# Fourth layer's tile attention: half of the weighings of values run on GpSimd, the other half stay on VectorE

## The chip, the cores and the metric

The kernel runs on one core of a Trainium2 chip. The metric is the device time of one execution in microseconds. TensorE (PE in the rows), VectorE (DVE), ScalarE (ACT), GpSimd (POOL) and SyncE (SP, which here only issues DMAs) each work through a queue of their own in order and meet by semaphores.

## The reference

Four layers of a graph network, each a message-passing part followed by a feed-forward part, run over 3125 nodes of width 256 and 50000 edges sorted by destination. The change touches the message passing of the fourth layer, cut to its core:

```python
def _L3_gnn_ref(x, edge_index, edge_attr, Wqkv, bqkv, Wk_rpe, bk_rpe, Wq_rpe, bq_rpe):
    qkv = x @ Wqkv + bqkv
    q = qkv[:, :DH].reshape(n, H, D)              # H = 16 heads, D = 8
    k = qkv[:, DH:2 * DH].reshape(n, H, D)
    v = qkv[:, 2 * DH:].reshape(n, H, DIM // H)   # 16 heads of 16 values
    s, t = (edge_index[0], edge_index[1])
    ke = k[t] + (edge_attr @ Wk_rpe + bk_rpe).reshape(e, H, D)
    qe = q[s] * SCALE + (edge_attr @ Wq_rpe + bq_rpe).reshape(e, H, D)
    compat = jnp.einsum('ehd,ehd->eh', qe, ke)
    attn = _segment_softmax(compat, s, n)
    msg = (v[t] * attn[..., None]).reshape(e, DIM)
    return jax.ops.segment_sum(msg, s, num_segments=n)
```

What moves from one engine to another is part of the product `v[t] * attn`.

## The kernel before

`tile_attention` does the edge work of three layers. For the fourth it is called at L3515 with the kind "attributes", 16 heads and 16 values a head. The edges, sorted by source, lie in 416 tiles of 128; 16 tiles (k = 0 to 15) make a group, so there are 26 groups (n), and two tiles make a pair (u = 0 to 7). Tiles of odd and even groups have buffers of their own (h = n % 2). The order on each engine is written out by hand, and the groups are unrolled.

For a group n:

- GpSimd (L1647 to L1659) gathers for each tile one row an edge, 256 values and 128 key numbers, into `other[h][:, k, :]`. Ahead of tiles 0, 4, 8 and 12 it waits until TensorE has summed the four tiles of group n - 2 that lie in the same places. Group n is thus gathered while group n - 1 is worked on.
- SyncE (L1661 to L1698) issues the small tables of a group: 8 DMAs of flags, 16 of links, 2 of joins, one of `hot_t` and 16 of edge records (`record`, L1691). Those for group n go out once VectorE has finished `top` (L2084) of group n - 2.
- VectorE's loop `score_pairs` (L1996) runs over the pairs. A step u adds the gathered keys (`key_of`, L1912), adds one or two sums of the group before to the node table (`add`, L1951), weighs one pair of the group before (`weigh_pair`, L1965: values times the attention weight of their head, in place, 128 x 512), sums by head the products of step u - 1 (L1923) and multiplies by the query (L1919). A step from 1 to 4 has two `add`. At u = 5 there is a `build` of the one-hot tile (L1892).
- TensorE looks up the queries (`look_unit`, L1767 and L1770) into two buffers in turn, so that unit u + 2 waits for L1919 of step u, and sums tiles 0 to 7 of the group before between the looks (`sums`, L1798).
- After the loop comes a chain in which VectorE and TensorE alternate: TensorE turns the scores (L1837), then turns the records of group n + 1 (`turn_attributes`, L1805, which waits for their DMAs), then sums tiles 8 and 9 of the group before; VectorE scans (L2040, L2045); TensorE takes the ends (L1849) and sums tiles 10 and 11; VectorE scans the line (L2060, L2061); TensorE carries (L1859) and sums tiles 12 to 15; VectorE makes `top` (L2078, L2084), TensorE returns it (L1867), VectorE makes `args` (L2091).
- ScalarE makes the attention weights of the group by an Exp (L1721, `weights_ready`).

At the end VectorE weighs the eight pairs of the last group and adds its sixteen sums.

Of the kernel before, what the change touches and what calls it, by code (L numbers as in the profile page):

```python
# [24 lines left out]
ALU, ACT, AX = mybir.AluOpType, mybir.ActivationFunctionType, mybir.AxisListType  # L25
# [78 lines left out]
def bc(ap, shape):  # L104
    return ap.broadcast_to(list(shape))
# [9 lines left out]
def groups(count, ring, group):  # L115


    for n in range(count):
        group(n // ring, n % ring, n, n >= ring, n == count - 1)
# [20 lines left out]
class Program:  # L140
# [1418 lines left out]
    def tile_attention(self, name, e, kind, heads, dim, table, acc, lookup, size, extra=None):  # L1559
# [9 lines left out]
        nc = self.nc  # L1569
        width, rows_w = heads * dim, table.shape[1]  # L1570
# [3 lines left out]
        cell = width + more * heads  # L1574
# [14 lines left out]
        with stack:  # L1589
# [52 lines left out]
            gathered = [[self.moved_sem(f"{name}_gathered{h}_{u}") for u in range(size // 4)] for h in slots]  # L1642
            flag_dmas = rows_heads + heads + 2
            rows_dmas = 2 if kind == "relation" else 1
            block = stack.enter_context(nc.Block())

            @block.gpsimd  # L1647
            def _(pool):
                def group(i, h, n, warm, last):
                    pool.wait_ge(index_in, n + 1)  # L1650
                    for k in range(size):
                        if warm and k % 4 == 0:
                            pool.wait_ge(summed, size * n - 2 * size + k + 4)
                        if k == 0 or (warm and k % 4 == 0):
                            pool.sem_inc(started, 1)
                        pool.indirect_dma_start(  # L1656
                            other[h][:, k, 0:rows_w], None, table,
                            bass.IndirectOffsetOnAxis(ap=picks[h][:, k:k + 1], axis=0)).then_inc(gathered[h][k // 4], 16)
                groups(count, 2, group)  # L1659

            @block.sync  # L1661
            def _(sp):
# [75 lines left out]
            def _(pe):  # L1738
# [44 lines left out]
                def sums(n, h, some):  # L1783
                    for k in some:
                        if not isinstance(n, int) or size * n + k >= banks:
                            pe.wait_ge(added, size * n + k - banks + 1)
                        if k % 8 == 0:
                            pe.wait_ge(hot_ready, eights * n + k // 8 + 1)
                        if attributes:
                            if k % 2 == 0:  # L1790
                                pe.wait_ge(weighed_pairs, pairs * n + k // 2 + 1)
                        elif not additive:
                            pe.wait_ge(weighed_tiles, heads * (size * n + k + 1))
                        elif k % 4 < 3:
                            pe.wait_ge(weighed_tiles, heads * (size // 4 * 3 * n + k // 4 * 3 + k % 4 + 1))
                        else:
                            pe.wait_ge(weighed_fourths, size // 4 * n + k // 4 + 1)
                        nc.tensor.matmul(sum_ps[k % banks][:], hot[:, k, :], other[h][:, k, 0:cell],  # L1798
                                         start=True, stop=True).then_inc(summed, 1)
# [78 lines left out]
            def _(dve):  # L1878
# [81 lines left out]
                def weigh_pair(n, h, u):  # L1960
                    if u == 0:
                        dve.wait_ge(weights_ready, n + 1)
                    some = slice(2 * u, 2 * u + 2)
                    values_of = other[h][:, some, 0:width].rearrange("p j (h d) -> p j h d", h=heads)
                    tt(values_of, values_of, bc(other[h][:, some, width:cell].unsqueeze(3), (128, 2, heads, dim)),  # L1965
                       ALU.mult).then_inc(weighed_pairs, 1)

                def score_additive(i, h, n, had, last):
                    past = n - 1
# [21 lines left out]
                def score_pairs(i, h, n, had):  # L1991
                    past = n - 1
                    if had:
                        block_of = blocks_of(past, 0)
                    for u in range(pairs):
                        key_made = key_of(i, h, n, u)  # L1996
                        if had and 1 <= u <= 4:
                            add(past, 2 * u - 2, block_of)
                        if had and attributes:
                            weigh_pair(past, 1 - h, u)  # L2000
                        if u > 0:
                            reduced[u - 1] = own.fire(sum_by_head(n, u - 1))
                        times_query(u, key_made)
                        if had and 1 <= u <= 4:
                            add(past, 2 * u - 1, block_of)
                        if u == 5:
                            build(n, 0)
                    dve.wait_ge(flags_in[h], 16 * flag_dmas * (i + 1))
                    if had:
                        mark_last(h)  # L2010
                    own.since(reduced[pairs - 2])
                    sum_by_head(n, pairs - 1).then_inc(scored, 1)
# [96 lines left out]
                    for k in range(3, size, 4):  # L2109
                        weigh_fourth(count - 1, (count - 1) % 2, k)  # L2110
                if attributes:
                    for u in range(pairs):
                        weigh_pair(count - 1, (count - 1) % 2, u)
                for k in range(size):
                    if k % 8 == 0:
# [1545 lines left out]
```

## Time and profile before

| | us |
|---|---|
| median of three runs | 6943.75 |
| lowest and highest | 6938.97 and 6951.7 |
| the profiled execution's own time | 6949.53 |
| its span in the profile | 6947.81 |
| stage of the fourth layer's tile attention, about | 5680 to 6615 |

The views of the profile give the start of an instruction or of a merged run of alike ones in microseconds from the span's start, its duration, engine, line, operation, names and shapes; in square brackets stands for how long the engine was idle just before, and what ended that. A duration can overlap the next start a little, since instructions are pipelined; the distance of two starts is then what an instruction costs its engine. GpSimd's rows of gathers show the making of the descriptors, not the transfer.

### The profile page before, as it was taken

The page shows a single profiled execution, that of the slowest core. Times are in us where ns is not written, and L with a number is a line of the kernel's source. Part 1 is how long each engine was busy: PE and PEld are TensorE (multiplying, and loading weights), DVE is VectorE, ACT ScalarE, POOL GpSimd, SP SyncE. Part 2 cuts the span into 40 slices and gives each one's busy share as a digit, 9 for nine tenths or more (in the row PEclk, how much of TensorE's full clock was granted, in tenths as well). Part 3 has the DMA queues.
Part 4 walks back from the last instruction along what each step waited for, and adds up shares of the span by engine and source line. Part 5 has one row for each costly group of instructions (what it writes and reads, how often), then busy time and mean ns, then how long its engine had stood idle before and what let it go on. Part 6 is the DMA issues. An engine that isn't in the chain of part 4 may idle for free. (4 is left out here: it accounts for less than half of the span.)

```text
span 6947.8 us, 73015 instructions
## 1 busy us (share of the span) xinstructions
PE 4250.8 (61%) x19528; PEld 3203.6 (46%) x19528; DVE 3642.6 (52%) x9098; ACT 1437.5 (21%) x4548; POOL 3186.0 (46%) x2990
## 2 busy tenths in 40 slices
PE   3444466519537763446955878732699237787765
PEld 3443344317424443445743444422588115555554
DVE  7684366721144434662226898954011238888833
ACT  2120255402100011101112545411222000000010
POOL 0481577436547740765723555502675314444400
PEclk9999677659856566558976787865899668888877
DMA  2211444216523320111114656510566334444300
GB/s 75 86 63 61 112 131 129 63 25 206 154 77 103 103 62 5 20 18 33 25 41 137 172 171 178 167 45 19 152 204 200 74 104 111 122 120 122 100 8 27
DMA packets 437422, 664.85 MB, mean 96 GB/s; under 512 B 175509, under 2 KB 308858, under 8 KB 434735
## 3 DMA queue, kind: packets, MB, share of 16 engines
q0 software_dynamic: 153952, 354.45, 19.6%
q1 hardware_dynamic: 262274, 287.63, 13.3%
q10 hardware_dynamic: 20800, 18.09, 0.9%
q8 instruction: 175, 2.87, 0.2%
q14 instruction: 221, 1.81, 0.1%
HBM read 598.14 MB, written 61.67 MB: 95 GB/s over the span
## 5 line engine op out<-in xcount | busy, mean ns | idle before, releaser
L1656 POOL DMA_INDIRECT L3g_edges_other<-L3g_table,L3g_edges_picks x416 | 428.4, 1030 | 576.5 <-PE L3g_edges_sum_ps L1798 271.7
L1656 POOL DMA_INDIRECT L2g_edges_other<-L2g_table,L2g_edges_picks x416 | 418.5, 1006 | 558.1 <-PE L2g_edges_sum_ps L1798 236.4
L1656 POOL DMA_INDIRECT L0g_edges_other<-L0g_other,L0g_edges_picks x416 | 428.1, 1029 | 239.5 <-issue 114.0
L1488 PE MATMUL L1g_edges_sum_ps<-L1g_edges_other,L1g_edges_hot 128*125 128x257 f32 x832 | 384.5, 613 | 195.4 <-DMA L1g_edges_other<-L1g_rows,L1g_edges_picks 115.4
L1464 POOL DMA_INDIRECT L1g_edges_other<-L1g_rows,L1g_edges_picks x416 | 407.4, 979 | 196.0 <-issue 111.2
L1733 ACT ACTIVATE L2g_edges_other<-L2g_edges_other 128x64 f32<-128x64 f32 x1664 | 399.9, 333 | 0.1
L875 POOL DMA_INDIRECT L1f_gat_edges_other<-L1f_gat_other,L1f_gat_edges_record x256 | 251.6, 983 | 309.8 <-DMA L1f_gat_edges_record<-gate_records 228.7
L1488 PEld LDWEIGHTS L1g_edges_sum_ps<-L1g_edges_other,L1g_edges_hot 128*125 128x125 f32 x832 | 220.4, 292 | 358.9 <-DMA L1g_edges_other<-L1g_rows,L1g_edges_picks 212.4
L1522 DVE TENSOR_TENSOR L1g_sums<-L1g_sums,L1g_edges_sum_ps 125x257 f32 x416 | 175.8, 423 | 301.6 <-PE L1g_edges_sum_ps L1488 290.8
L1798 PE MATMUL L2g_edges_sum_ps<-L2g_edges_other,L2g_edges_hot 128*125 128x260 f32 x832 | 320.3, 507 | 20.2 <-DVE all_XT L1951 14.6
L1798 PE MATMUL L0g_edges_sum_ps<-L0g_edges_other,L0g_edges_hot 128*125 128x264 f32 x832 | 293.6, 496 | 54.9 <-DVE all_XT L1951 37.3
L1767 PE MATMUL L3g_edges_look_ps<-L3g_rpe,L3g_edges_attr_t 128*128 128x256 f32 x832 | 304.6, 452 | 23.2 <-DVE L3g_edges_product L1919 22.2
L1733 ACT ACTIVATE L0g_edges_other<-L0g_edges_other 128x64 f32<-128x64 f32 x1248 | 299.2, 333 | 0.1
L576 POOL DMA_INDIRECT src_records<-L1f_experts_src_record,L1f_experts_src_place x204 | 258.7, 1268 | 72.8 <-issue 72.5
L1798 PE MATMUL L3g_edges_sum_ps<-L3g_edges_other,L3g_edges_hot 128*125 128x272 f32 x832 | 285.2, 478 | 6.1 <-DVE L3g_edges_other L1965 4.1
L547 POOL DMA_INDIRECT gate_records<-place_src_gate_pairs,place_src_gate_place x176 | 238.5, 1355 | 59.7 <-issue 56.0
L576 POOL DMA_INDIRECT src_records<-experts_tiles_src_record,_experts_tiles_src_place x196 | 231.9, 1183 | 59.7 <-issue 59.4
L1951 DVE TENSOR_TENSOR all_XT<-all_XT,L0g_edges_sum_ps 125x264 f32 x416 | 178.3, 429 | 127.9 <-PE L0g_edges_sum_ps L1798 95.1
L1798 PEld LDWEIGHTS L0g_edges_sum_ps<-L0g_edges_other,L0g_edges_hot 128*125 128x125 f32 x832 | 174.1, 233 | 151.5 <-DVE all_XT L1951 113.9
L1777 PE MATMUL L2g_edges_look_ps<-all_X,L2g_edges_hot_t 125*128 x832 | 177.9, 297 | 107.2 <-DVE L2g_edges_kinds L1902 60.2
L2978 PE MATMUL L2f_experts_tiles_up<-L2f_experts_tiles_xt,L2f_experts_tiles_w1s 128*128 128x256 f32 x1088 | 241.9, 381 | 2.4 <-DVEq L3073 1.2
L2990 PE MATMUL L2f_experts_tiles_down<-L2f_experts_tiles_w2s,L2f_experts_tiles_hid 128*128 128x256 f32 x1088 | 242.0, 381 | 0.0
(901 smaller groups left out, 10177.6 us busy)
## 6 DMA issues: line engine op xcount, KB each, us to landing
L2f_experts_tiles_w1s<-in_L_ffn_W SPq DMA_DIRECT2D x34, 1024.0 KB
L2f_experts_tiles_w2s<-in_L_ffn_W SPq DMA_DIRECT2D x34, 1024.0 KB
L0f_experts_tiles_w1s<-in_L_ffn_W SPq DMA_DIRECT2D x34, 512.0 KB
L0f_experts_tiles_w2s<-in_L_ffn_W SPq DMA_DIRECT2D x34, 512.0 KB, 4.3
L2g_edges_kinds<-to_dst_types SPq DMA_DIRECT2D x26, 512.0 KB
L0g_edges_hot_t<-to_dst_local_rows SPq DMA_DIRECT2D x13, 1000.0 KB
L2g_edges_hot_t<-to_dst_local_rows SPq DMA_DIRECT2D x26, 500.0 KB
L3g_edges_hot_t<-to_src_local_rows SPq DMA_DIRECT2D x26, 500.0 KB
```

What stands on the lines that cost most here:

```text
L547: pool.indirect_dma_start(self.gate_records, bass.IndirectOffsetOnAxis(ap=place[:, c:c + 1], axis=0), pairs[:, c, :], None).then_inc(self. ...
L576: pool.indirect_dma_start(self.src_records, bass.IndirectOffsetOnAxis(ap=place[:, c:c + 1], axis=0), record[:, c, :], None).then_inc(self. ...
L875: pool.indirect_dma_start(other[h][:, k, :], None, other_table, bass.IndirectOffsetOnAxis(ap=other_index[h](k), axis=0)).then_inc(gathered ...
L1464: pool.indirect_dma_start(other[h][:, k, 0:width], None, table, bass.IndirectOffsetOnAxis(ap=picks[h][:, k:k + 1], axis=0)).then_inc(gathe ...
L1488: nc.tensor.matmul(sum_ps[k % 4][:], hot[h][:, k, :], other[h][:, k, :], start=True, stop=True)\
L1656: pool.indirect_dma_start(other[h][:, k, 0:rows_w], None, table, bass.IndirectOffsetOnAxis(ap=picks[h][:, k:k + 1], axis=0)).then_inc(gath ...
L1733: nc.scalar.activation(other[h][:, k, at_j], other[h][:, k, at_j], ACT.Copy, scale=other[h][:, k, width + j:width + j + 1]).then_inc(weigh ...
L1767: nc.tensor.matmul(to[:, j, :], attr_t[h][:, k // 4, :], extra[:, k % 4, :], start=True, stop=False)
L1798: nc.tensor.matmul(sum_ps[k % banks][:], hot[:, k, :], other[h][:, k, 0:cell], start=True, stop=True).then_inc(summed, 1)
L1951: tt(here, here, sum_ps[k % banks][:].unsqueeze(1), ALU.add).then_inc(added, 1)
L2978: ins = nc.tensor.matmul(up[m % 4][:, 0:SLOTS], w1s[h][:, c, 128 * m:128 * (m + 1)], xt[h][:, c, :], start=(c == 0), stop=(c == KC - 1))
L2990: ins = nc.tensor.matmul(down[k][:, 0:D], hid[h][:, m, 128 * k:128 * (k + 1)], w2s[h][:, m, :], start=(m == 0), stop=(m == hc - 1))
```

## The change

In the fourth layer, pairs 4 to 7 of every group are weighed by GpSimd and no longer by VectorE; pairs 0 to 3 stay. The instruction is the same, issued by a helper `weigh` for both engines. GpSimd weighs those of group n - 2 ahead of its gathers for group n, after a wait for the weights of group n - 2, and those of the last two groups behind all gathers. TensorE's sums of tiles 8 to 15 wait for a new semaphore `late_pairs`. The other two layers that use `tile_attention` keep their instructions.

```diff
--- before.py
+++ after.py
@@ -1642,12 +1642,26 @@
             gathered = [[self.moved_sem(f"{name}_gathered{h}_{u}") for u in range(size // 4)] for h in slots]
             flag_dmas = rows_heads + heads + 2
             rows_dmas = 2 if kind == "relation" else 1
+            late_pairs = r.sem("late_pairs")
             block = stack.enter_context(nc.Block())
+
+            def weigh(engine, h, u):
+                some = slice(2 * u, 2 * u + 2)
+                values_of = other[h][:, some, 0:width].rearrange("p j (h d) -> p j h d", h=heads)
+                return engine.tensor_tensor(values_of, values_of,
+                                            bc(other[h][:, some, width:cell].unsqueeze(3), (128, 2, heads, dim)), ALU.mult)
 
             @block.gpsimd
             def _(pool):
+                def weigh_late(n, h):
+                    pool.wait_ge(weights_ready, n + 1)
+                    for u in range(pairs // 2, pairs):
+                        weigh(nc.gpsimd, h, u).then_inc(late_pairs, 1)
+
                 def group(i, h, n, warm, last):
                     pool.wait_ge(index_in, n + 1)
+                    if attributes and warm:
+                        weigh_late(n - 2, h)
                     for k in range(size):
                         if warm and k % 4 == 0:
                             pool.wait_ge(summed, size * n - 2 * size + k + 4)
@@ -1657,6 +1671,9 @@
                             other[h][:, k, 0:rows_w], None, table,
                             bass.IndirectOffsetOnAxis(ap=picks[h][:, k:k + 1], axis=0)).then_inc(gathered[h][k // 4], 16)
                 groups(count, 2, group)
+                if attributes:
+                    for n in (count - 2, count - 1):
+                        weigh_late(n, n % 2)
 
             @block.sync
             def _(sp):
@@ -1787,8 +1804,10 @@
                         if k % 8 == 0:
                             pe.wait_ge(hot_ready, eights * n + k // 8 + 1)
                         if attributes:
-                            if k % 2 == 0:
-                                pe.wait_ge(weighed_pairs, pairs * n + k // 2 + 1)
+                            if k % 2 == 0 and k < 8:
+                                pe.wait_ge(weighed_pairs, pairs // 2 * n + k // 2 + 1)
+                            elif k % 2 == 0:
+                                pe.wait_ge(late_pairs, pairs // 2 * n + (k - 8) // 2 + 1)
                         elif not additive:
                             pe.wait_ge(weighed_tiles, heads * (size * n + k + 1))
                         elif k % 4 < 3:
@@ -1960,10 +1979,7 @@
                 def weigh_pair(n, h, u):
                     if u == 0:
                         dve.wait_ge(weights_ready, n + 1)
-                    some = slice(2 * u, 2 * u + 2)
-                    values_of = other[h][:, some, 0:width].rearrange("p j (h d) -> p j h d", h=heads)
-                    tt(values_of, values_of, bc(other[h][:, some, width:cell].unsqueeze(3), (128, 2, heads, dim)),
-                       ALU.mult).then_inc(weighed_pairs, 1)
+                    weigh(nc.vector, h, u).then_inc(weighed_pairs, 1)
 
                 def score_additive(i, h, n, had, last):
                     past = n - 1
@@ -1996,7 +2012,7 @@
                         key_made = key_of(i, h, n, u)
                         if had and 1 <= u <= 4:
                             add(past, 2 * u - 2, block_of)
-                        if had and attributes:
+                        if had and attributes and u < pairs // 2:
                             weigh_pair(past, 1 - h, u)
                         if u > 0:
                             reduced[u - 1] = own.fire(sum_by_head(n, u - 1))
@@ -2109,7 +2125,7 @@
                     for k in range(3, size, 4):
                         weigh_fourth(count - 1, (count - 1) % 2, k)
                 if attributes:
-                    for u in range(pairs):
+                    for u in range(pairs // 2):
                         weigh_pair(count - 1, (count - 1) % 2, u)
                 for k in range(size):
                     if k % 8 == 0:
```

On GpSimd, from the gathers of the second group on, with the waits of each row. The names behind "waits" are those of the first use of a reused semaphore, so only the place of a wait is to be read. Before:

```order
L1656 DMA L3g_edges_other<-L3g_table,L3g_edges_picks 128x384 [waits place_src_placed]
L1656 DMA L3g_edges_other<-L3g_table,L3g_edges_picks 128x384 x15
L1656 DMA L3g_edges_other<-L3g_table,L3g_edges_picks 128x384 [waits place_src_placed,dst_find_started]
L1656 DMA L3g_edges_other<-L3g_table,L3g_edges_picks 128x384 x3
L1656 DMA L3g_edges_other<-L3g_table,L3g_edges_picks 128x384 [waits dst_find_started]
```

and the same place now:

```order
L1670 DMA L3g_edges_other<-L3g_table,L3g_edges_picks 128x384 [waits place_src_ranked]
L1670 DMA L3g_edges_other<-L3g_table,L3g_edges_picks 128x384 x15
L1651 TENSOR_TENSOR L3g_edges_other<-L3g_edges_other 128x2x256 [waits L0g_edges_summed,place_src_ranked]
L1651 TENSOR_TENSOR L3g_edges_other<-L3g_edges_other 128x2x256 x3
L1670 DMA L3g_edges_other<-L3g_table,L3g_edges_picks 128x384 [waits dst_find_loaded]
L1670 DMA L3g_edges_other<-L3g_table,L3g_edges_picks 128x384 x3
```

Four weighings stand between the last gather of one group and the first of the next, and take over the wait for the index.

On VectorE, in the loop of a group, from pair 4's weighing to the one-hot tile of step 5. Before:

```order
L1965 TENSOR_TENSOR L3g_edges_other<-L3g_edges_other 128x2x256
L1923 TENSOR_REDUCE L3g_edges_score<-L3g_edges_product 128x2x16
L1919 TENSOR_TENSOR L3g_edges_product<-L3g_edges_product,L3g_edges_look_ps 128x256
L1951 ISA
L1951 TENSOR_TENSOR all_XT<-all_XT,L3g_edges_sum_ps 125x272
L1912 TENSOR_TENSOR L3g_edges_product<-L3g_edges_other,L3g_edges_look_ps 128x256
L1965 TENSOR_TENSOR L3g_edges_other<-L3g_edges_other 128x2x256
L1923 TENSOR_REDUCE L3g_edges_score<-L3g_edges_product 128x2x16
L1919 TENSOR_TENSOR L3g_edges_product<-L3g_edges_product,L3g_edges_look_ps 128x256
L1892 TENSOR_TENSOR L3g_edges_hot<-all_places,L3g_to_src_local 128x1000
```

and the same place now:

```order
L1942 TENSOR_REDUCE L3g_edges_score<-L3g_edges_product 128x2x16
L1938 TENSOR_TENSOR L3g_edges_product<-L3g_edges_product,L3g_edges_look_ps 128x256
L1970 ISA
L1970 TENSOR_TENSOR all_XT<-all_XT,L3g_edges_sum_ps 125x272
L1931 TENSOR_TENSOR L3g_edges_product<-L3g_edges_other,L3g_edges_look_ps 128x256
L1942 TENSOR_REDUCE L3g_edges_score<-L3g_edges_product 128x2x16
L1938 TENSOR_TENSOR L3g_edges_product<-L3g_edges_product,L3g_edges_look_ps 128x256
L1911 TENSOR_TENSOR L3g_edges_hot<-all_places,L3g_to_src_local 128x1000
```

The two weighings are gone from there, and so are those of pairs 6 and 7 behind; the rest keeps its order.

## Rows read from the trace of the kernel before

**Rows 1.** The page, busy time of each engine (share of the span) and instructions
```profile
PE 4250.8 (61%) x19528; PEld 3203.6 (46%) x19528; DVE 3642.6 (52%) x9098; ACT 1437.5 (21%) x4548; POOL 3186.0 (46%) x2990
```

**Rows 2.** Busy time of each engine in 25 periods of the stage, clock, DMA
```profile
5716.00:6570.00 854.00, 679.24 (x3480) 497.46 (x3479) 730.91 (x1749) 37.58 (x99) 401.20 (x388) 0.84 0.44 119
```

**Rows 3.** Groups of VectorE's instructions in that stretch: busy, mean ns, idle before
```profile
L1965 DVE TENSOR_TENSOR L3g_edges_other<-L3g_edges_other 128x512 f32<-128x512 f32 x194 | 132.7, 684 | 0.0
```

**Rows 4.** Timeline of VectorE in the loop of one group
```profile
6122.10 0.68 DVE L1965 TENSOR_TENSOR L3g_edges_other<-L3g_edges_other 128x512 f32<-128x512 f32 x1
...
6124.39 0.68 DVE L1965 TENSOR_TENSOR L3g_edges_other<-L3g_edges_other 128x512 f32<-128x512 f32 x1
...
6130.57 0.41 DVE L1912 TENSOR_TENSOR L3g_edges_product<-L3g_edges_other,L3g_edges_look_ps 128x256 f32<-128x256 f32 x1
6130.90 0.68 DVE L1965 TENSOR_TENSOR L3g_edges_other<-L3g_edges_other 128x512 f32<-128x512 f32 x1
6131.50 0.41 DVE L1923 TENSOR_REDUCE L3g_edges_score<-L3g_edges_product 128x32 f32<-128x256 f32 x1
```

**Rows 5.** Timeline of TensorE in the same group
```profile
6129.67 0.33 PE L1770 MATMUL L3g_edges_look_ps<-all_XH,L3g_edges_hot_t 125*128 x3
...
6137.84 1.06 PE L1805 MATMUL L3g_edges_attr_ps<-all_ident,L3g_edges_record 128*128 128x128 f32 x4
```

**Rows 6.** Timeline of ScalarE and of GpSimd around the same group
```profile
6116.35 0.64 ACT L1721 ACTIVATE L3g_edges_other<-L3g_edges_args 128x256 f32<-128x256 f32 x1 [4.64 <-DVEq L2097]
...
6119.99 1.39 POOL L1656 DMA_INDIRECT L3g_edges_other<-L3g_table,L3g_edges_picks  x1 [0.30 <-issue]
6125.07 0.95 POOL L1656 DMA_INDIRECT L3g_edges_other<-L3g_table,L3g_edges_picks  x1 [3.68 <-issue]
...
6134.48 0.95 POOL L1656 DMA_INDIRECT L3g_edges_other<-L3g_table,L3g_edges_picks  x1 [0.30 <-issue]
6143.53 1.10 POOL L1656 DMA_INDIRECT L3g_edges_other<-L3g_table,L3g_edges_picks  x1 [8.11 <-PE L3g_edges_sum_ps L1798]
```

**Rows 7.** Timeline of SyncE's issues, three groups
```profile
5782.11 12.52 SPq L1691 DMA_DIRECT2D L3g_edges_record<-src_records  x16
...
6113.66 3.57 SPq L1669 DMA_DIRECT2D L3g_edges_flags<-to_src_flags  x8
...
6123.92 10.71 SPq L1691 DMA_DIRECT2D L3g_edges_record<-src_records  x16
...
6193.64 9.70 SPq L1691 DMA_DIRECT2D L3g_edges_record<-src_records  x16
```

**Rows 8.** Timeline of TensorE, the turning of the records after the first and third
```profile
5796.73 1.09 PE L1805 MATMUL L3g_edges_attr_ps<-all_ident,L3g_edges_record 128*128 128x128 f32 x4 [0.47 <-DMA L3g_edges_record<-src_records]
...
6206.63 1.09 PE L1805 MATMUL L3g_edges_attr_ps<-all_ident,L3g_edges_record 128*128 128x128 f32 x4 [0.32 <-DMA L3g_edges_record<-src_records]
```

**Rows 9.** Timelines of GpSimd and VectorE at the kernel's start and in the second layer
```profile
3.92 1.85 POOL L227 CAST all_hi_wide<-all_places 128x2000 bf16<-128x2000 f32 x1
5.71 0.52 POOL L228 CAST all_lo_wide<-all_lo_values 128x400 bf16<-128x400 f32 x1
...
3194.92 9.99 DVE L2729 SCALAR_TENSOR_TENSOR all_X<-L1f_experts_b2s,L1f_gates,all_X 125x256 f32<-125x256 f32 x25 [15.82 <-DMA L1f_experts_b2s<-in_L_ffn_b]
...
3203.47 1.84 POOL L569 COPY L1f_experts_src_record<-L1f_experts_src_ends 125x204 int32<-125x204 int32 x1 [13.67 <-DMA L1f_experts_src_attr<-in_edge_attr]
3205.18 0.53 POOL L570 COPY L1f_experts_src_record<-L1f_experts_src_ends 125x204 int32<-125x204 int32 x1
```

**Rows 10.** Timelines of GpSimd and VectorE, merge step of the second layer
```profile
3110.42 3.13 POOL L2242 IOTA f_gat_edges_merge_number<- 128x3125 f32 x1 [20.44 <-SPq L2214]
...
3110.61 0.66 DVE L2258 TENSOR_TENSOR L1f_gat_edges_merge_diag<-all_ident,L1f_gat_last_state 128x512 f32<-128x512 f32 x1
...
3111.42 2.21 DVE L2260 TENSOR_SCALAR L1f_gat_edges_merge_shut<-all_by_gate_before 128x128 f32<-128x128 f32 x1
```

**Rows 11.** Timeline of VectorE behind the last group
```profile
6598.83 4.91 DVE L1965 TENSOR_TENSOR L3g_edges_other<-L3g_edges_other 128x512 f32<-128x512 f32 x8
```

## The prediction

> **What bounds the kernel now.** I read the busy shares first: VectorE is busy for 52% of the whole span and GpSimd for 46% [rows 1], which says nothing of one stage. In the stage of the change I read the busy time of each engine over 25 periods: 854 us, or 34.2 us a group, in which VectorE is busy for 730.9 us (86%), TensorE for 679.2, GpSimd for 401.2 [rows 2]. VectorE sets the pace of the loop: its weighings never have an idle moment ahead of them [rows 3], and each costs it 0.60 us from its start to the next one's (6130.90 to 6131.50, [rows 4]). GpSimd has room: it stands still from 6121.38 to 6125.07 and from 6135.43 to 6143.53, waiting for sums [rows 6].
>
> A second chain runs beside the loop and is almost as long. SyncE starts a group's DMAs when `top` is made (6113.66) and ends them at 6123.92 + 10.71 = 6134.63 [rows 7]; TensorE needs the last of them at 6137.84 [rows 5], 3.2 us later. In two groups the records were what TensorE waited for, and there that gap was 2.1 us (5782.11 + 12.52 = 5794.63 to 5796.73) and 3.3 us (6203.34 to 6206.63) [rows 7, 8]. So a record lands some 2.3 us after its issue, seldom 3.3. Over the 24 groups after the first two the gap is 3.6 us or more in 15, 3.1 to 3.3 in six, 2.1 to 2.8 in three; what is above 2.3 is room. SyncE's chain starts at `top` and runs through the records back to the next `top`, so a faster VectorE doesn't shorten it.
>
> **VectorE's part.** Four weighings of 0.60 us go from steps 4 to 7, 2.4 us a group. Step 5's key instruction would come 0.60 us earlier, at 6129.97 [rows 4], but its look-up ends at 6130.00 on TensorE [rows 5] and has to be signalled: 0.3 us of waiting is new. The one-hot tile in step 5 (1.2 us of VectorE) gives TensorE time for the next two looks. So 2.1 us remain, all of it on the path, since the turn of the scores waits for this loop's end.
>
> **GpSimd's part.** The trace has no product of two tiles on GpSimd. Its one-input casts took 1.85 us for 2000 columns and 0.52 for 400 [rows 9], so 0.83 us for 1000 and 0.19 fixed: 512 columns with one input would take 0.6 us, and with two inputs read one behind the other 2 x 0.43 + 0.19 = 1.04. The bounds are 0.6 us below and, above, the longest that a small GpSimd instruction took here, 1.84 [rows 9]. I take 1.1, an estimate from the two casts. Four make 4.4 us, and some 5 with the gaps. They start when the last gather of the group before is made (6121.38); the weights are long there (6116.35 + 0.64 = 6116.99) [rows 6], so the new wait costs nothing. Alone they would end at 6126.5, and the next eight gathers, at 6125.07 before, would shift by 1.5 us and end at 6137 in place of 6135.43, in an idle time that lasts to 6143.53 [rows 6]. The sums of tiles 8 and on, which wait for them, begin only behind 6137.84 + 1.06 [rows 5]. Queued behind the new wait are only gathers, which feed VectorE half a period later. All that is hidden; the cover goes only if GpSimd loses more than 6 us a group.
>
> **Two engines reading at once.** The weighings on GpSimd fall on 6121.4 to 6126.5, just where VectorE's own for pairs 1, 2 and 3 start (6122.10, 6124.39 and, one step of 2.29 further, about 6126.7) [rows 4]. What does the trace show of that? A GpSimd copy that normally takes 0.53 us took 1.84 when VectorE was in a run of instructions with two inputs in SBUF: they ended at 3204.91, the copy at 3205.31 [rows 9]. And a VectorE instruction of 128 columns took 2.21 us and ended at 3113.63 with GpSimd's long iota, which ended at 3113.55, while one with two inputs, 0.66 us long, passed beside it unhurt; the iota reads nothing [rows 10]. The bounds for a VectorE weighing that meets one on GpSimd are thus 0 (it passes, as beside the iota) and a wait for the other's end. I take the wait, since the copy, which reads, was held by just such VectorE instructions. Worked through with 1.1 us: GpSimd's first runs to 6122.6 and holds pair 1 for 0.5 us; its second waits for that and runs to 6124.4; pair 2, now due at 6124.9, meets the third, which runs to 6125.6, and waits 0.6 to 0.7; the fourth runs behind it to 6127.4; pair 3 comes at 6127.8, free. VectorE loses 1.1 to 1.3 us a group, I take 1.2. By the same walk a GpSimd time of 1.0 gives 0.7 to 0.9, one of 1.4 up to 2.1, and one of 1.6 again 0.9.
>
> The Trainium skill's page "SBUF — State Buffer", section "Who interferes with whom", has this as a rule: a VectorE instruction with two SBUF inputs and a GpSimd instruction that reads SBUF exclude each other for the whole of an instruction; the held copy agrees (1.84 against 0.53 us). It speaks against this change. Its page "GPSIMD Engine Reference", section 3.1, has 4497 ns for an addition of 2048 columns on GpSimd; an estimate from it is 1.1 to 1.2 us for 512, by which the sum would be about the same or 4 us worse.
>
> **The sum.** VectorE's loop gains 2.1 - 1.2 = 0.9 us a group. In the 15 groups with room enough all of it comes: 13.5 us. In the six with 0.8 to 1.0 us of room I take 0.7, for 4.2; in the three with next to none 0.2, for 0.6. The last group, with no records to turn, gives 0.9. That makes 19. The eight gathers now start about 3 us later (6128 against 6125) and end together with the records or after them; for records that land later by some tenths I take off 3. Behind the last group VectorE's eight weighings (4.91 us, 0.61 each [rows 11]) become four, which saves 2.4, while GpSimd's four run at the same moment and can hold each of them; between -2 and +2, taken as 0. The result is -16 us. From the profiled execution's own 6949.5 us that gives 6933.5; this execution lies 5.8 us above the median of the three runs, and from the median, 6943.75, it gives 6928, the forecast.
>
> **Rivals.**
> First, nothing is held: VectorE's weighings pass GpSimd's as L2258 passed the iota. For it: VectorE's other instructions of the loop have one input in PSUM and nothing shows them held. Then 2.1 us a group, cut by the records' room: eight groups give 2.1, seven 1.3 to 1.9, six 0.9, three 0.3, about 35 us; with 2.1 for the last group and 2.4 behind it 39.5. Time 6904. Against it stands the copy.
>
> Second, the gain is eaten: GpSimd's weighing takes 1.2 to 1.4 us and VectorE loses 1.5 to 2.1 us a group, or the records land later by a microsecond since gathers are still moving. Then 0 to 0.6 us a group remain. Time 6938.
>
> Third, slower: the GpSimd instruction is longer than 2.0 us, for a broadcast input or for its change-over from making descriptors. By the same walk pairs 1 to 3 are each held by more than a microsecond: at 2.4 us VectorE loses 3.2 us and the loop is 1.1 us longer, in 25 groups 28 us. Time 6972. It decides from a hold of more than 2.1 us a group, that is, from a GpSimd time of about 2.1. Against it: no GpSimd instruction of this size took that long, and it would be more than three times the one-input figure.
>
> That the change doesn't do what it says can be left out: the four weighings stand in GpSimd's queue.
>
> **How the numbers follow.** Forecast (held in part, -8 to -28): 0.45. Nothing held: 0.22. Eaten: 0.20. Slower: 0.13. A measurement of this kernel can tell about 0.2%, 14 us, from no change, so faster means below 6930. The first rival is wholly faster, the forecast is so in seven cases of ten (0.31), and the second gives none; the forecast's rest and the second, 0.33, count as the same, with little of the second on the slow side. Faster 0.53, same 0.33, slower 0.14. The range for 8 in 10 runs from 6902, just below the case with nothing held, to 6952, where the third rival begins; what it leaves out is most of the third and the edges.
>
> **What would show it.** In the changed kernel's profile: GpSimd's L1651 at a mean near 1.1 us and four a group; VectorE's L1651 with a mean above 684 ns, some rows at 1.2 or more, for pairs 1 and 2 (if 684 stays, nothing is held and the first rival holds); a wait of about 0.3 us ahead of the key instruction of step 5; more rows of TensorE's turning of the records that end a wait for their DMAs (two in 854 us before); a distance of 33.3 us between the first issues of flags, 34.1 before; GpSimd's first gather of a group near 6128 - 6113.66 = 14 us behind the flags. The prediction is wrong if L1651 on GpSimd takes 2 us or more, or if TensorE waits for the records in most groups.

## The result, and the profile after

The changed kernel takes 7003.95 us (median of four runs, 7003.41 to 7006.47) against 6947.31 us of the kernel before, run beside it: a ratio of 1.0084, with a 95% interval of 1.0066 to 1.0101. It is 57 us slower, where 16 us faster was forecast, and outside the range of 6902 to 6952. Its profiled execution has a span of 7002.3 us against 6947.8.

The busy time of each engine over the same 854 us of the stage, as in [rows 2] (stretch, length, then busy time and instructions of PE, PEld, DVE, ACT, POOL, granted clock, DMA share, GB/s):

```profile
5716.00:6570.00 854.00, 646.50 (x3222) 471.03 (x3222) 711.33 (x1539) 35.41 (x93) 455.93 (x453) 0.83 0.40 110
```

Fewer instructions fit in: the groups have become longer. TensorE's turning of the scores marks a group; the two rows below are the third and the last of them before, and the two behind those the same after.

```profile
5795.65 0.61 PE L1837 MATMUL L3g_edges_turn_ps<-all_ident,L3g_edges_score 128*128 128x128 f32 x2 [3.50 <-DVE L3g_edges_score L1923]
...
6584.53 0.66 PE L1837 MATMUL L3g_edges_turn_ps<-all_ident,L3g_edges_score 128*128 128x128 f32 x2 [3.50 <-DVE L3g_edges_score L1923]
```

```profile
5786.96 0.41 PE L1856 MATMUL L3g_edges_turn_ps<-all_ident,L3g_edges_score 128*128 128x128 f32 x2 [2.29 <-DVE L3g_edges_score L1942]
...
6636.76 0.41 PE L1856 MATMUL L3g_edges_turn_ps<-all_ident,L3g_edges_score 128*128 128x128 f32 x2 [2.29 <-DVE L3g_edges_score L1942]
```

Over 23 groups that is 34.30 us a group before and 36.95 after, 2.65 us more, and 61 us for the 23. (The mark came 8.7 us earlier in this execution, by small differences in the stages ahead, which the change doesn't touch.)

The groups of instructions in the stretch, to be held against [rows 3], show where it went:

```profile
L1651 DVE TENSOR_TENSOR L3g_edges_other<-L3g_edges_other 128x512 f32<-128x512 f32 x92 | 143.5, 1560 | 0.0
```

```profile
L1651 POOL TENSOR_TENSOR L3g_edges_other<-L3g_edges_other 128x512 f32<-128x512 f32 x92 | 95.0, 1068 | 20.5 <-ACT L3g_edges_picks L1719 20.2
```

GpSimd's weighing costs 1.07 us, as forecast. VectorE's now has a mean of 1.56 us in place of 0.68, and the mean hides what happens: by the view of line L1651 (min, median and max in ns) the median is what it was, and the longest is 4.47.

```profile
L1651 POOL TENSOR_TENSOR L3g_edges_other<-L3g_edges_other x104: 1046/1060/1501, 5728.5 to 6656.0; 128x512 f32<-128x512 f32 x104
L1651 DVE TENSOR_TENSOR L3g_edges_other<-L3g_edges_other x104: 679/684/4466, 5730.6 to 6656.5; 128x512 f32<-128x512 f32 x104
```

The timelines of GpSimd and of VectorE at one group show whom it meets:

```profile
6174.99 4.09 POOL L1651 TENSOR_TENSOR L3g_edges_other<-L3g_edges_other 128x512 f32<-128x512 f32 x4
```

```profile
6174.83 0.44 DVE L1970 TENSOR_TENSOR all_XT<-all_XT,L3g_edges_sum_ps 125x272 f32 x1 [0.33 <-PE L3g_edges_sum_ps L1817]
6175.18 4.46 DVE L1651 TENSOR_TENSOR L3g_edges_other<-L3g_edges_other 128x512 f32<-128x512 f32 x1
6179.56 0.41 DVE L1942 TENSOR_REDUCE L3g_edges_score<-L3g_edges_product 128x32 f32<-128x256 f32 x1
```

VectorE's weighing of pair 1 starts 0.19 us behind the first of GpSimd's four and ends at 6179.64, 0.56 us behind the last of them (6179.08): it is held through all four. The idle column shows 0.0; a hold is inside an instruction's own duration, and only its length against its usual length tells of it.

TensorE waits for the weighing that is held. In the 854 us it stood still for it 0.7 us in all before, and 89.7 us after (us in total, times, longest):

```profile
PE L3g_edges_sum_ps L1798 <- DVE L3g_edges_other L1965: 0.7, 1, 0.7
```

```profile
PE L3g_edges_sum_ps L1817 <- DVE L3g_edges_other L1651: 89.7, 40, 3.4
```

No row of TensorE there waits for a weighing of GpSimd.

### The profile page after: what moved, and what is told of

It is laid out like the page before. It is cut to its first block and busy times, and to the rows that moved or that the text cites. A ratio compares the mean times of both kernels' runs of the same rounds, so it can differ in the third digit from the quotient of the medians.

```text
span 7002.3 us, 73040 instructions
## 1 busy us (share of the span) xinstructions
PE 4284.4 (61%) x19528; PEld 3223.0 (46%) x19528; DVE 3674.0 (52%) x8994; ACT 1438.8 (21%) x4548; POOL 3264.8 (47%) x3094
## 5 line engine op out<-in xcount | busy, mean ns | idle before, releaser
L1670 POOL DMA_INDIRECT L2g_edges_other<-L2g_table,L2g_edges_picks x416 | 410.6, 987 | 568.0 <-PE L2g_edges_sum_ps L1817 244.7
L1670 POOL DMA_INDIRECT L3g_edges_other<-L3g_table,L3g_edges_picks x416 | 413.9, 995 | 533.2 <-PE L3g_edges_sum_ps L1817 310.4
L1488 PEld LDWEIGHTS L1g_edges_sum_ps<-L1g_edges_other,L1g_edges_hot 128*125 128x125 f32 x832 | 218.7, 290 | 360.1 <-DMA L1g_edges_other<-L1g_rows,L1g_edges_picks 211.0
L1817 PE MATMUL L3g_edges_sum_ps<-L3g_edges_other,L3g_edges_hot 128*125 128x272 f32 x832 | 307.0, 508 | 102.0 <-DVE L3g_edges_other L1651 98.8
L1817 PEld LDWEIGHTS L3g_edges_sum_ps<-L3g_edges_other,L3g_edges_hot 128*125 128x125 f32 x832 | 177.9, 235 | 156.6 <-issue 112.6
L1817 PEld LDWEIGHTS L0g_edges_sum_ps<-L0g_edges_other,L0g_edges_hot 128*125 128x125 f32 x832 | 175.7, 235 | 153.6 <-DVE all_XT L1970 116.1
```

The source lines that it names most:

```text
L1488: nc.tensor.matmul(sum_ps[k % 4][:], hot[h][:, k, :], other[h][:, k, :], start=True, stop=True)\
L1670: pool.indirect_dma_start(other[h][:, k, 0:rows_w], None, table, bass.IndirectOffsetOnAxis(ap=picks[h][:, k:k + 1], axis=0)).then_inc(gath ...
```

## Experiments

Three theories stood at the start. **Hold over a run**: VectorE's instruction with two inputs in SBUF waits until GpSimd's whole run of weighings is done. **Late hand-overs**: the change costs its time in waits between the engines, with gathers or late pairs that come too late. **Clock**: TensorE runs slower, since it pauses more. All kernels were timed against the kernel before on the same chip (its medians beside them were 6942.3 to 6950.4). The last two columns are read from one profiled execution each: holds are the mean excess over 0.685 us of VectorE's weighings, summed over a group. That execution was 19 us faster than its kernel's median for e7_runs_of_two, and 21 and 14 us slower for e10_memset_between and e8_five, so by the median those groups are some 0.8 us longer and some 0.8 and 0.6 us shorter than the column says.

| kernel | ratio to before (95%) | median us | us a group | held, us a group |
|---|---|---|---|---|
| before | 1 | 6947.3 | 34.3 | 0 |
| changed | 1.0084 (1.0066 to 1.0101) | 7004.0 | 36.9 | 3.6 |
| e4_drop | 0.9927 (0.9902 to 0.9953) | 6897.9 | 32.0 | 0 |
| e6_memset | 0.9936 (0.9920 to 0.9953) | 6899.4 | 32.2 | 0 |
| e3_own_wait | 0.9924 (0.9908 to 0.9941) | 6895.9 | 32.2 | 0.7 |
| e7_runs_of_two | 0.9969 (0.9958 to 0.9980) | 6920.3 | 32.9 | 1.9 |
| e10_memset_between | 1.0089 (1.0073 to 1.0106) | 7004.4 | 37.4 | 3.7 |
| e1_spread | 0.9976 (0.9967 to 0.9986) | 6934.1 | 33.9 | 0.1 |
| e5_extra | 1.0238 (1.0221 to 1.0255) | 7110.1 | 40.9 | over 4 |
| e9_extra_wait | 1.0107 (1.0090 to 1.0124) | 7016.1 | 37.1 | 1.2 |
| e8_five | 0.9912 (0.9896 to 0.9929) | 6887.8 | 32.2 | 0.8 |
| e8_six | 0.9924 (0.9908 to 0.9941) | 6885.7 | 31.9 | 0.5 |

**e4_drop: what the relief of VectorE is worth.**

```diff
                     for u in range(pairs // 2, pairs):
-                        weigh(nc.gpsimd, h, u).then_inc(late_pairs, 1)
+                        pool.sem_inc(late_pairs, 1)
```

> The changed kernel with GpSimd's weighings left out (the values of pairs 4 to 7 go into the sums unweighed) and only their semaphore raised, at the same place. It shows what taking four weighings from VectorE is worth without any hold: forecast 2.1 us a group less what the records' chain on SyncE takes back, so a period of 32.4 to 33 and 6895 to 6915 in all, with TensorE's turning of the records waiting for their DMAs in about half of the groups. If the records' chain takes back all of it, 6935 or more.

Measured 0.9927, which is 50 us, and 32.0 us a group. The relief is real: 2.3 us a group. The records' chain takes part of it back, in more groups than before: over 854 us, 14 rows of waiting in place of two (the view counts 15, and in its 70.1 us is one start-up wait of 53.6).

```profile
PE L3g_edges_attr_ps L1824 <- DMA L3g_edges_record<-src_records: 70.1, 15, 53.6
```

**e5_extra: the GpSimd work alone, added to the kernel before.**

```diff
+                def products(n):
+                    pool.wait_ge(weights_ready, n + 1)
+                    pool.wait_ge(spare_done, 4 * n)
+                    for u in range(4):
+                        nc.gpsimd.tensor_tensor(spare[2 + u][:], spare[0][:], spare[1][:], ALU.mult).then_inc(spare_done, 1)
...
                     pool.wait_ge(index_in, n + 1)
+                    if attributes and warm:
+                        products(n - 2)
```

> The kernel before, with all eight weighings still on VectorE, and four products of the same 128x512 size on spare tiles put on GpSimd where the change has its weighings, back to back. Hold theory: one VectorE weighing a group (pair 1) lasts until all four are done, 4.4 us in place of 0.68, so the period of a group grows from 34.2 by 3.8 to 5 us (the upper figure if TensorE's clock falls in the pause it gets): 7040 to 7075 us in all. Rival, that the change costs its time by late gathers or by the weighings' waits between engines and not by the hold: nothing waits for these products, VectorE's weighings stay at 0.68 us and the time stays within 10 us of before.

Nobody waits for these products, and yet 160 us were lost, so the hold needs no late hand-over to cost time. (That late hand-overs aren't what the changed kernel suffers from is shown by e3_own_wait, which has the same ones and is faster than before.) It is more than the 90 to 125 us expected: one weighing a group takes 4.7 to 5.3 us, a hold of some 4, where the period grew by 6.6. The products take 1.26 us each (median), not the 1.06 of the weighings, so the run is longer than the expectation had it. What is above the hold comes back under the clock.

**e6_memset: GpSimd busy at the same place without reading.** Each weighing becomes `nc.gpsimd.memset(spare[u][:], 0.5)` of 1036 columns.

> The changed kernel with GpSimd's four weighings replaced, at the same place and back to back, by four memsets of 1036 columns on spare tiles (about 0.95 us each, 3.8 us in all; the values of pairs 4 to 7 go unweighed). GpSimd is as busy as in the changed kernel but reads nothing. If what holds VectorE is GpSimd's reading, its weighings stay at 0.68 us, the period is 31.5 to 33 and the time 6890 to 6910, as with the weighings left out. If any compute instruction on GpSimd holds it, one weighing a group lasts about 4.2 us and the time is 6990 or more.

```profile
L1653 DVE TENSOR_TENSOR L3g_edges_other<-L3g_edges_other x104: 681/685/692, 5748.0 to 6555.3; 128x512 f32<-128x512 f32 x104
```

```profile
L1662 POOL MEMSET L3g_edges_spare<- x104: 959/978/990, 5745.8 to 6555.2; 128x1036 f32 x104
```

A run of 3.9 us on GpSimd, back to back, held no weighing by more than 0.01 us, though half of them (48 of 96 in the loops) ran at the same time as a memset, and the kernel is as fast as with the work left out. What holds an instruction with two inputs in SBUF is the reading, as the iota of [rows 10] and the copy of [rows 9] had it. The Trainium skill's page "SBUF — State Buffer", section "Who interferes with whom", says the same of a VectorE instruction with two SBUF inputs; the traces agree in that, with 0.69 us beside memsets and 4.46 beside weighings. The page has the second instruction wait for the end of the first; 4.46 us is longer than that would give, 1.06 + 0.68, and here the measurement decides.

**e3_own_wait: the run broken up by waits.**

```diff
                     for u in range(pairs // 2, pairs):
+                        pool.wait_ge(late_pairs, pairs // 2 * n + u - pairs // 2)
                         weigh(nc.gpsimd, h, u).then_inc(late_pairs, 1)
```

> The changed kernel with one edit: GpSimd waits for the end of each weighing before it starts the next, so that the four are no longer back to back. If GpSimd keeps the shared reads over a run of queued instructions, VectorE's weighing now gets in at the first end: its longest falls from 4.46 to under 1.8 us, the period from 36.9 to about 34, in all 6930 to 6950. Rival, that GpSimd holds them as long as it has any weighing left: the longest stays at 4.4 and the time near 7004.

It is 0.9924: one wait turns 57 us lost into some 53 gained, more than the 0 to 20 expected. The timelines of VectorE and GpSimd in one group:

```profile
5970.53 1.44 DVE L1651 TENSOR_TENSOR L3g_edges_other<-L3g_edges_other 128x512 f32<-128x512 f32 x1
...
5973.58 0.99 DVE L1651 TENSOR_TENSOR L3g_edges_other<-L3g_edges_other 128x512 f32<-128x512 f32 x1
...
5976.18 0.68 DVE L1651 TENSOR_TENSOR L3g_edges_other<-L3g_edges_other 128x512 f32<-128x512 f32 x1
```

```profile
5970.34 5.15 POOL L1651 TENSOR_TENSOR L3g_edges_other<-L3g_edges_other 128x512 f32<-128x512 f32 x4
```

Pair 1 is held for 0.76 us, to the end of GpSimd's first; pair 2 for 0.31; pair 3 not at all: 1.07 us in this group, the walk of the prediction nearly to the letter. The mean over the groups is lower, 0.7. GpSimd's four now take 5.15 us in place of 4.09, since VectorE holds two of them in turn (1.40 and 1.39 us in place of 1.06).

**e7_runs_of_two: the dose.**

```diff
+                        if u == 6:
+                            pool.wait_ge(late_pairs, pairs // 2 * n + 2)
                         weigh(nc.gpsimd, h, u).then_inc(late_pairs, 1)
```

> The changed kernel with one wait: GpSimd waits for the end of its second weighing before it starts the third, so the run of four becomes two runs of two. If the hold lasts as long as the run that is queued, VectorE's longest weighing is near 2.1 + 0.7 = 2.8 us at most, 2.3 typically, between 1.58 (no run) and 4.46 (run of four); VectorE gains 2.4 and loses 1.6 to 2.6 us a group, and the time is 6915 to 6955. If two in a row already behave like single ones, it is near 6896.

```profile
L1651 DVE TENSOR_TENSOR L3g_edges_other<-L3g_edges_other x104: 676/874/2597, 5723.4 to 6553.9; 128x512 f32<-128x512 f32 x104
```

The longest weighing is 2.60 us, between 1.58 with single ones and 4.47 with runs of four, and the time lies between those of the two kernels: in the loops the hold goes by the run's length.

**e10_memset_between: does a gap without reads end the hold?**

```diff
                         weigh(nc.gpsimd, h, u).then_inc(late_pairs, 1)
+                        nc.gpsimd.memset(spare[u - 4][:], 0.5).then_inc(spare_done, 1)
```

> The changed kernel with a small memset (64 columns, about 0.2 us, reads nothing) on GpSimd behind each of its weighings, and no wait between them. The queue is never empty, but between two weighings GpSimd reads nothing. If an instruction without reads between two that read is enough to let VectorE in, its longest weighing falls to under 2 us and the time to 6895 to 6925. If the hold goes on as long as instructions follow each other without a wait, it is about 5 us and the time 7010 to 7035.

It doesn't. The time, 7004.4, is a little below the 7010 to 7035 expected, and the longest weighing has 4.74 us. The timelines of GpSimd and VectorE:

```profile
6040.27 1.07 POOL L1653 TENSOR_TENSOR L3g_edges_other<-L3g_edges_other 128x512 f32<-128x512 f32 x1
6041.27 0.16 POOL L1663 MEMSET L3g_edges_spare<- 128x64 f32 x1
6041.38 1.06 POOL L1653 TENSOR_TENSOR L3g_edges_other<-L3g_edges_other 128x512 f32<-128x512 f32 x1
```

```profile
6040.45 4.74 DVE L1653 TENSOR_TENSOR L3g_edges_other<-L3g_edges_other 128x512 f32<-128x512 f32 x1
```

The weighing on VectorE ends at 6045.19, again behind the fourth on GpSimd. In the rows the memset begins 0.07 us before the weighing ahead of it ends, and the next weighing 0.05 us before the memset ends: GpSimd's instructions overlap at their edges, and with a wait between them they can't. One could think that this overlap is why VectorE is not let in, but the changed kernel itself speaks against it. Behind its last group VectorE's four weighings meet GpSimd's last four, which are back to back too:

```profile
6651.69 5.84 POOL L1651 TENSOR_TENSOR L3g_edges_other<-L3g_edges_other 128x512 f32<-128x512 f32 x4 [29.23 <-ACT L3g_edges_other L1738]
```

```profile
6652.67 5.41 DVE L1651 TENSOR_TENSOR L3g_edges_other<-L3g_edges_other 128x512 f32<-128x512 f32 x4
```

There the two engines take turns: VectorE's take 1.02, 1.54, 1.54 and 1.54 us and GpSimd's 1.45, 1.50, 1.50 and 1.50, though GpSimd's overlap by 0.03 to 0.04 us at each edge. What differs in the rows is that GpSimd's first weighing was itself held (1.45 us); in the 24 loops in which VectorE was held to the run's end it was not (1.06 to 1.08 us). So in these rows a run keeps VectorE out to its end where it started unhindered. That is a pattern and not a cause, which stays open; a gap of another kind (a register instruction, say) was not tried.

**e1_spread: single weighings behind the gathers of tiles 2 to 5.** `weigh_one(n - 2, h, pairs // 2 + k - 2)` stands behind the gather for 2 <= k < 6, and nothing ahead of the gathers.

> The changed kernel with GpSimd's four weighings not ahead of the gathers but one each behind the gathers of tiles 2, 3, 4 and 5. Hold theory: at most one weighing of 1.06 us can be met at a time and there is a gather of 1.25 us between two, VectorE loses at most 1 us a group and gains 2.1 to 2.4, so the period is 32.5 to 33.5 and the time 6905 to 6935. Rival, that late gathers or TensorE's sums behind GpSimd's weighings cost the time: the period stays above 35 us, and TensorE is seen to wait for GpSimd's weighings of pairs 4 to 7.

VectorE's weighings inside the loop are free again (median 0.683), but that says nothing of the gather between: only one of the 96 in the loops still runs at the same time as one of GpSimd's. And only 0.9976 came of it, at the slow edge of what was expected, because other instructions are met now, which the expectation had left out. The groups of instructions over 854 us:

```profile
L1916 DVE TENSOR_TENSOR L3g_edges_hot<-all_places,L3g_to_src_local 128x1000 f32<-128x1000 f32 x51 | 75.9, 1488 | 3.6
...
L1922 DVE TENSOR_SCALAR L3g_edges_hot_t<-L3g_edges_hot_t,all_lane 125x2048 bf16<-125x2048 bf16 x25 | 47.4, 1894 | 1.3
```

The one-hot tile, also of two SBUF inputs, has 1.49 us in place of 1.20, and the making of `hot_t`, one-input and in bf16, 1.89 in place of 0.75. That is 0.6 + 1.1 = 1.7 us a group, most of the relief. In one group, GpSimd's weighings and the two instructions of VectorE:

```profile
5815.14 1.06 POOL L1651 TENSOR_TENSOR L3g_edges_other<-L3g_edges_other 128x512 f32<-128x512 f32 x1
...
5818.15 1.07 POOL L1651 TENSOR_TENSOR L3g_edges_other<-L3g_edges_other 128x512 f32<-128x512 f32 x1
...
5820.39 1.07 POOL L1651 TENSOR_TENSOR L3g_edges_other<-L3g_edges_other 128x512 f32<-128x512 f32 x1
```

```profile
5815.40 1.87 DVE L1916 TENSOR_TENSOR L3g_edges_hot<-all_places,L3g_to_src_local 128x1000 f32<-128x1000 f32 x1
...
5820.02 2.00 DVE L1922 TENSOR_SCALAR L3g_edges_hot_t<-L3g_edges_hot_t,all_lane 125x2048 bf16<-125x2048 bf16 x1
```

The one-hot tile ends at 5817.27, 1.07 us behind the weighing that it met and 0.88 ahead of the next: it ran during the gather between, without any wait of GpSimd for itself. `hot_t` begins 0.37 us ahead of the weighing that it meets, and is held all the same until that has ended.

**e9_extra_wait: the added products again, each behind a wait for the one before.** The edit is `pool.wait_ge(spare_done, 4 * n + u)` ahead of each product of e5_extra.

> As the run with four products added on GpSimd to the kernel before (7110 us), but with a wait for the end of each product before the next. If nearly all of those 160 us came from the hold over the run and what follows from it, VectorE now loses about 1 us a group: 6965 to 6990. If the products cost by their mere work beside VectorE, it stays above 7050.

More than half of the 160 us is gone, but 1.0107 (74 us) is far above the 20 to 40 expected. The hold is 1.2 us a group, and the group 2.8 us longer. The groups differ in length with the same work, and their granted clock differs with them; of the two below the first has the larger hold, 1.6 us against 1.1, and is the shorter (stretch of one group, columns as above):

```profile
5798.85:5833.82 34.97, 24.86 (x141) 18.05 (x141) 31.04 (x71) 1.47 (x4) 22.36 (x20) 0.94 0.44 118
...
5906.30:5943.94 37.64, 30.21 (x140) 22.06 (x141) 30.94 (x72) 1.46 (x4) 21.85 (x20) 0.77 0.41 110
```

The same is seen in the changed kernel:

```profile
5862.34:5900.07 37.73, 28.73 (x141) 20.95 (x141) 31.24 (x68) 1.47 (x4) 20.00 (x20) 0.82 0.40 110
5900.07:5934.75 34.68, 24.51 (x141) 18.00 (x141) 30.84 (x68) 1.47 (x4) 19.54 (x19) 0.95 0.40 109
```

Both of these groups have one weighing of 4.46 us. At a mean clock of 0.82 TensorE is busy for 28.7 us with the same 141 matmuls, at 0.95 for 24.5, and the group takes 3.0 us more. So it is throughout: of the 19 groups with the full hold four ran at 0.95 and took 34.6 or 34.7 us, fourteen at 0.82 and took 37.5 to 38.1, and one at 0.79 took 40.0. The kernel before shows the same with no hold at all, in one of its groups beside the one ahead of it:

```profile
6171.52:6205.65 34.13, 27.23 (x140) 19.98 (x141) 29.62 (x72) 1.46 (x4) 16.55 (x16) 0.85 0.45 122
6205.65:6242.73 37.08, 30.27 (x140) 21.93 (x141) 29.75 (x72) 1.47 (x4) 17.38 (x16) 0.77 0.40 112
```

VectorE's work is the same to 0.13 us, TensorE waited 0.32 us for a record, and the group is 2.95 us longer. So the third theory holds as a second term, not as a rival: around the hold TensorE pauses, and its clock falls behind it. In the group of 6138 it is

```profile
6138.00:6142.00 4.00, 1.25 (x10) 0.79 (x9) 4.00 (x3) 0.00 (x0) 3.36 (x4) 1.00 0.35 121
6142.00:6146.00 4.00, 3.93 (x15) 2.98 (x16) 3.24 (x10) 0.00 (x0) 1.41 (x2) 0.60 0.38 92
```

1.25 us of work in 4 while VectorE is held, then a mean clock of 0.60, a mix of 2.4 and mostly 1.2 GHz. The kernel before has falls of its own (0.84 over the stage, [rows 2]), so what counts is the balance.

**e8_five and e8_six: more pairs on GpSimd, with the waits of e3_own_wait.** The bounds of the pairs become 3 and 2 in place of 4, in GpSimd's range, VectorE's two loops and TensorE's waits.

> The changed kernel with a wait between GpSimd's weighings and five pairs on GpSimd (3 to 7), three on VectorE. VectorE is relieved of 0.6 us a group more, 15 us in all; GpSimd's work a group grows by 1.3 us to about 27 of 31. If VectorE's loop bounds, 6880 to 6892; if the records' chain on SyncE bounds by now, no gain: 6893 to 6905, with more rows of TensorE waiting for the records.

> As the kernel with five pairs on GpSimd and a wait between them, with six pairs (2 to 7) there and two on VectorE. GpSimd has then 20.7 + 7.5 us of work in a period of 31 and its gathers for the next group begin 1.3 us later; TensorE needs pair 2 in the loop already. If VectorE's loop still bounds, 6875 to 6885; if the records' chain bounds, 6885 to 6895; if TensorE now waits for GpSimd's pairs 2 and 3, 6900 to 6930.

0.9912 and 0.9924: neither can be told from e3_own_wait (0.9924). Their medians lie 8 to 10 us lower, but those of the kernel before, beside them, lie 4 and 8 us lower too. So the further relief of 15 us a pair didn't come, or came in small part. By their times alone, 6887.8 and 6885.7, the expectations would have read the first as VectorE's loop still binding and would have left the second open, at the border of two ranges. TensorE waits for the records in 11 and 14 rows of 854 us, against 8 with four pairs, as a binding records' chain would have it; but these waits are 11.1 and 14.2 us in all against 9.9, which is too little to account for what is missing. e4_drop, where VectorE has no hold at all, is no faster either. What a further relief of VectorE runs into is therefore not shown. Any of the three kernels with waits beats both the kernel before and the changed one.

## Why the prediction was wrong

**The step that failed is the walk in "Two engines reading at once".** It let pair 1 in behind GpSimd's first weighing ("its second waits for that") and so on in turn, for 1.2 us a group. The mechanism was right, down to reading as its condition, and so was each duration, but in the loops the hold lasts for the queued run: four times 1.02 us, 3.8 us on the one weighing that meets it, in 19 of the 25 groups, and 2.8 to 3.2 in five more. The rows hinted at it: the copy of [rows 9] was held until VectorE's run of 25 had ended, though each of those instructions took only 0.4 us. I read the row for whether there is a hold and not for how long. e3_own_wait makes the chip do what the prediction assumed, and shows 1.07 us in the group above and 0.7 in the mean. The two signs that the prediction named for being wrong, a GpSimd weighing of 2 us or more and TensorE waiting for the records in most groups, both stayed out: neither asked for the length of one weighing of VectorE.

**The point from which it turns slower** was put at a hold of 2.1 us a group, and reached by a GpSimd instruction of over 2 us. The point was about right: e7_runs_of_two, with 1.9 us, is still faster. It was passed by four instructions of 1.06 instead.

**The relief, 2.4 us less 0.3 of waiting for a look-up**, measured 2.3 (e4_drop), clock included. The price of 1.1 us for GpSimd's instruction measured 1.06. GpSimd's gathers have stayed hidden, as forecast: nothing on VectorE or TensorE waits for them longer than before.

**Behind the last group** the prediction took 0, with each of VectorE's four weighings possibly held. They were: the four take 5.41 us, against 4.91 for the eight of [rows 11], so 0.5 us were lost there.

**The records' chain** was sized about right for the fast case. The rival with nothing held said 6904; e4_drop and e6_memset measured 6898 and 6899. In the changed kernel it plays no part, since its groups are longer: two waits in the whole stage behind its start-up, both in the first groups.

**The size of the loss.** By the rows over 854 us: -2.4 us for the weighings gone, 4 x (1.560 - 0.684) = +3.5 held, and VectorE idle for (854 - 711.3) / 23.1 = 6.2 us a group against (854 - 730.9) / 24.9 = 4.9, +1.2. That makes 2.3 of the measured 2.65; the rest is in VectorE's busy time, which as a whole grows by 711.3 / 23.1 - 730.9 / 24.9 = 1.4 us a group and not by the 3.5 - 2.4 = 1.1 of these two terms. The term of +1.2 was missing from every rival: the pause that the hold gives TensorE (89.7 us in 23.1 groups, 3.9 us a group) and the slower clock behind it. How much of the 1.2 is the clock and how much plain waiting was not separated. An estimate: TensorE's own 140 matmuls a group take (646.50 / 3222 - 679.24 / 3480) x 140 = 0.8 us more, and about that much of the 1.2 can be clock. In the same way part of what e3_own_wait gains beyond the forecast of 16 us (it has 0.88 over the stage in place of 0.84) is clock.

## What to carry to other kernels

Where elementwise work that reads SBUF is given to GpSimd beside a busy VectorE, break up its run. Here four queued back to back lost 57 us, and two at a time or single ones gained. A wait of GpSimd for its own last instruction, or a gather between two, limited what a two-input instruction of VectorE lost to one GpSimd instruction; without it, in the loops, it lost what was left of the run. Look then for where the pieces fall, since other instructions, such as the scaling that makes `hot_t`, are held as well. A hold doesn't appear as idle time in a profile: compare the longest duration of an instruction with its median.

## What the runs showed of the hardware that was not expected

GpSimd keeps a two-input instruction of VectorE out over a run of instructions that follow each other without a wait: 4.46 us for four weighings of 1.06, 2.60 for two, 1.58 at most for single ones, and 4.74 for four with a memset of 0.16 us between each two. Four memsets of 0.98 us held no weighing of VectorE. It isn't so for every run: where GpSimd's first weighing had itself been held, as behind the last group, the two engines took turns through four that were back to back, at 1.5 us each. Where GpSimd waits for itself the two engines take turns, and GpSimd is held too: its weighings have a median of 1.38 us in e3_own_wait in place of 1.06.
